# Probability-value products in two places of a head group instead of three, with new slots for every unit

### Which function is being tuned?

```python
h = layernorm(x) * (1 + ca) + sa
q, k, v = (h @ Wq, h @ Wk, h @ Wv)            # 16 heads, 16 numbers each
scores = where(causal, q @ k.T / sqrt(8), -inf)
probs = softmax(scores)
x = x + ga * ((probs @ v) @ Wo)
h = layernorm(x) * (1 + cb) + sb
xr = mu_r * h + (1 - mu_r) * h_prev; xk = mu_k * h + (1 - mu_k) * h_prev
x = x + gb * (sigmoid(xr @ W_r.T) * (relu(xk @ W_k.T) ** 2 @ W_v.T))
```

### Which lines change?

The products of a group are issued at two places, blocks 0 and 1 in slot 40 and blocks 2 and 3 in slot 44, where they were issued in slots 36, 40 and 44. The chain of shifts on GpSimd, the four masks and the copy of the product to SBUF have slots of their own, and the tables have other slots for most units. No instruction is added or taken away, and no buffer changes.

```diff
@@ -33,39 +33,42 @@
 
 LAG = 24
 MT_AT = 16
-SHIFT_AT = 18
-PV_AT = (36, 40, 44)
-COPY_AT = 45
+SHIFT_AT = 17
+PV_BLOCKS = ((0, 1), (2, 3))
+PV_AT = (40, 44)
+CHAIN_AT = 10
+MASK_AT = (31, 35, 36, 40)
+COPY_AT = 44
 OT_AT = 47
 
 PE_AT = {
-    "HT": (-45,), "Q0": (-41, -39), "K0": (-31, -29), "Q1": (-23, -22), "K1": (-10, -9),
-    "V0": (10, 13), "V1": (34, 37), "OB0": (63,), "OB1": (89,), "WO": (93, 94, 97, 98),
-    "H2T": (110,), "KT": (117, 118), "R": (123, 125), "KV": (127, 129),
+    "HT": (-45,), "Q0": (-42, -39), "K0": (-31, -30), "Q1": (-23, -21), "K1": (-10, -9), "V0": (9, 10),
+    "V1": (29, 32), "OB0": (63,), "OB1": (88,), "WO": (93, 94, 94, 98), "H2T": (110,), "KT": (117, 117),
+    "R": (123, 127), "KV": (130, 133),
 }
 ACT_AT = {
-    "HT": -44, "Q0": -38, "Q0_mid": -36, "K0": -28, "K0_mid": -26, "Q1": -21, "Q1_mid": -19,
-    "K1": -8, "K1_mid": -6, "V0": 14, "V1": 38, "OB0": 64, "OB1": 90, "H2T": 111,
-    "half_k": 112, "half_r": 114, "KT": 119, "R": 126,
+    "HT": -44, "Q0": -39, "Q0_mid": -36, "K0": -29, "K0_mid": -24, "Q1": -21, "Q1_mid": -15, "K1": -9,
+    "K1_mid": -8, "V0": 10, "V1": 36, "OB0": 64, "OB1": 91, "H2T": 111, "half_k": 112, "half_r": 114, "KT": 118,
+    "R": 126,
 }
 DVE_AT = {
-    "stats_a": -56, "stats_b": -55, "aggr": -54, "norm_a": -50, "norm_b": -49,
-    "Q0": -37, "K0": -27, "Q1": -20, "K1": -7, "x1": 99, "stats1_a": 100, "stats1_b": 101,
-    "aggr1": 102, "norm1_a": 105, "norm1_b": 106, "mix_k": 114, "mix_r": 116, "KV": 130,
+    "stats_a": -55, "stats_b": -54, "aggr": -53, "norm_a": -50, "norm_b": -48, "Q0": -37, "K0": -28, "Q1": -20,
+    "K1": -9, "x1": 99, "stats1_a": 100, "stats1_b": 101, "aggr1": 102, "norm1_a": 104, "norm1_b": 105,
+    "mix_k": 113, "mix_r": 120, "KV": 132,
 }
 POOL_AT = {
-    "std": -53, "std1": 103,
-    "Q0": -35, "K0": -25, "Q1": -18, "K1": -5, "wo": 58, "wv": 84, "square": 120, "y": 131,
+    "std": -52, "std1": 104, "Q0": -38, "K0": -26, "Q1": -17, "K1": -7, "wo": 57, "wv": 84, "square": 122,
+    "y": 136,
 }
 SP_AT = {
-    "x": -92, "save_Q0": -29, "save_K0": -22, "save_Q1": -16, "stack_0": -12, "save_K1": -4, "stack_1": 0,
-    "stack_2": 12, "stack_3": 24, "x_res": 56, "store": 134,
+    "x": -94, "save_Q0": -29, "save_K0": -23, "save_Q1": -13, "stack_0": -11, "save_K1": 1, "stack_1": 1,
+    "stack_2": 16, "stack_3": 22, "x_res": 57, "store": 137,
 }
 
 GATE_AT = 20
 GATES = 4
 SPARE_UNITS = tuple(PE_AT)
-LAST_SLOT = 136
+LAST_SLOT = 137
 
 P1_BLOCKS = (((3, 0),), ((2, 0),), ((0, 0), (1, P)))
 P2_BLOCKS = (((0, 0),), ((1, 0),), ((2, 0), (3, 2 * P)))
@@ -528,7 +531,7 @@
                     shift_turn(group_due(MT_AT, S))
                 if group_due(OT_AT, S) is not None:
                     out_turn(group_due(OT_AT, S))
-                for off, kbs in zip(PV_AT, ((0,), (1,), (2, 3))):
+                for off, kbs in zip(PV_AT, PV_BLOCKS):
                     if group_due(off, S) is not None:
                         pv_blocks(group_due(off, S), kbs)
                 for u, b, piece in due(PE_AT, S):
@@ -942,9 +945,9 @@
             inverse_std(0, 1)
             low_part("K1", 0)
             for S in range(END + 1):
-                if group_due(SLOTS, S) is not None:
-                    shift_rows(group_due(SLOTS, S))
-                for kb, off in enumerate((LAG + 5, LAG + 9, LAG + 13, LAG + 13)):
+                if group_due(CHAIN_AT, S) is not None:
+                    shift_rows(group_due(CHAIN_AT, S))
+                for kb, off in enumerate(MASK_AT):
                     if group_due(off, S) is not None:
                         mask_probs(group_due(off, S), kb)
                 for what, b, _ in due(POOL_AT, S):
```

### What does the profiler show before the change?

The page is one execution under the profiler, slowest core; times in us unless marked ns, Lnnn a source line. Parts: engine busy times, 40 slices in busy tenths (PEclk is TensorE's granted clock), DMA queues, the critical chain, the costliest instruction groups (busy, mean ns, idle before and its releaser), DMA issues. The chain is left out here.

```text
span 434.3 us, 9270 instructions
## 1 busy us (share of the span) xinstructions
PE 379.7 (87%) x2924; PEld 224.4 (52%) x2924; DVE 349.2 (80%) x1362; ACT 288.0 (66%) x598; POOL 198.9 (46%) x393
## 2 busy tenths in 40 slices
PE   3577898999999998999899998999999989998834
PEld 3445434545555554565456554555556544653424
DVE  3687898788988898989988898989998898863323
ACT  1413776767687776877697768777787758677512
POOL 4123444355546455455435654555645443545320
PEclk9969999999999999999999999999999999999986
DMA  3495635462644554553536364453355431200000
GB/s 132 96 223 170 219 130 149 139 202 92 189 152 143 178 138 133 166 177 128 143 124 206 114 178 138 152 186 119 127 174 177 146 112 57 82 3 28 0 24 24
DMA packets 47354, 57.20 MB, mean 132 GB/s; under 512 B 4251, under 2 KB 41163, under 8 KB 47307
## 3 DMA queue, kind: packets, MB, share of 16 engines
q1 hardware_dynamic: 46603, 55.77, 40.6%
q10 hardware_dynamic: 704, 0.86, 1.0%
HBM read 28.91 MB, written 25.69 MB: 126 GB/s over the span
## 5 line engine op out<-in xcount | busy, mean ns | idle before, releaser
L710 DVE CUSTOM_DVE_ANT_0 sq<-sq,causal 128x256 f32<-128x256 f32 (+3 forms) x512 | 242.0, 511 | 40.2 <-PE sq L401 31.8
L549 ACT ACTIVATE probs<-st 128x384 f32<-128x384 f32 (+1 forms) x384 | 197.6, 530 | 88.5 <-PE st L369 85.5
L401 PE MATMUL sq<-k_stack,q_stack 96*128 96x256 bf16 (+3 forms) x512 | 134.7, 306 | 17.4 <-DVE max_row L710 6.6
L369 PE MATMUL st<-q_stack,k_stack 99*128 99x128 bf16 (+3 forms) x512 | 132.7, 300 | 7.7 <-ACT probs L549 4.9
L885 POOL TENSOR_SCALAR_AFFINE_SELECT probs<-probs 128x512 f32<-128x512 f32 x128 | 80.1, 643 | 48.2 <-ACT probs L549 47.7
L401 PEld LDWEIGHTS sq<-k_stack,q_stack 96*128 96x128 bf16 x512 | 47.5, 98 | 86.1 <-DVE max_row L710 30.9
L425 PE MATMUL po<-probs,v_ones 128*32 128x512 f32 (+3 forms) x1024 | 88.8, 442 | 0.0
L710 DVE DVE_READ_ACCUMULATOR2_ANT max_row<- 128x1 f32 x512 | 71.6, 140 | 0.0
L369 PEld LDWEIGHTS st<-q_stack,k_stack 99*128 99x128 bf16 x512 | 47.4, 98 | 35.1 <-ACT probs L549 23.1
L897 POOL TENSOR_TENSOR parts<-rest,parts 128x512 bf16<-128x512 f32 x30 | 34.9, 1162 | 46.6 <-ACT parts L606 46.5
L459 PE MATMUL spare<-hT,w_qk 128*128 128x256 f32 x116 | 36.3, 397 | 1.0 <-ACT hT L578 1.0
(11 more groups left out here) (84 smaller groups left out, 418.0 us busy)
## 6 DMA issues: line engine op xcount, KB each, us to landing
stacks_dram<-parts SPq DMA_DIRECT2D x30, 384.0 KB, 3.0
q_stack<-stacks_dram SPq DMA_DIRECT2D x30, 384.0 KB
k_stack<-stacks_dram SPq DMA_DIRECT2D x30, 384.0 KB
stacks_dram<-parts SPq DMA_DIRECT2D x30, 256.0 KB, 3.1
stacks_dram<-parts SPq DMA_DIRECT2D x30, 128.0 KB, 3.0
x_in<-in_x_dram SPq DMA_DIRECT2D x8, 256.0 KB, 8.7
x_res<-in_x_dram SPq DMA_DIRECT2D x8, 256.0 KB, 6.6
out_dram<-y SPq DMA_DIRECT2D x8, 256.0 KB, 7.8
```

Of the source, the lines that this page charges most:

```text
L369: last = nc.tensor.matmul(st_bank[n % ST][:, at:at + N - kb * P], lhsT=k_stack[0:SHIFTED, pg, h, kb * P:(kb + 1) * P], rhs=q_stack[0:SHIFT ...
L401: last = nc.tensor.matmul(sq_bank[n % SQ][:, at:end], lhsT=q_stack[0:STACK, g, h, qb * P:(qb + 1) * P], rhs=k_stack[0:STACK, g, h, 0:(qb + ...
L549: nc.scalar.activation(probs[:, gg % 2, h, lo:hi], st_bank[n % ST][:, 0:hi - lo], ACT.Exp, scale=SCALE).then_inc(st_read, 1)
L710: last = nc.vector.tensor_tensor_reduce(out=row, in0=row, in1=causal[:, N - (qb + 1) * P:N], scale=1.0, scalar=LOWEST, op0=ALU.add, op1=AL ...
```

### What were the times without the change?

| what | value |
|---|---|
| time, median of 3 runs | 438.43 us (437.91 to 439.93) |
| the profiled execution | 436.2 us |
| span of its profile | 434.3 us |
| TensorE matmuls (PE) | 379.7 us busy, 87% |
| VectorE (DVE) | 349.2 us busy, 80% |
| ScalarE (ACT) | 288.0 us busy, 66% |
| GpSimd (POOL) | 198.9 us busy, 46% |
| mean granted TensorE clock | 0.975 |

### Faster or slower?

Slower: a run takes 0.64% more time than it did.

| what | before | after |
|---|---|---|
| median of 20 runs | 438.31 us (434.79 to 444.68) | 440.37 us (438.22 to 444.77) |
| ratio after to before | | 1.0064, 95% interval 1.0033 to 1.0095 |
| span of the profiled execution | 434.3 us | 438.6 us |

The change made the kernel slower by 0.64%, some 2 to 3 us. The profiled executions differ by 4.3 us, more than the medians do, so a single profile is used here for causes and the medians for sizes.

A forecast was written before the change was run, and what follows sets the result against it. TensorE, busy 47.09 of 50 us, was taken to set the time, plus waits in which it and VectorE both stand still. 438.4 - 3 (joining) - 2.5 (stack) + 1 (longer burst) gave about 434 us, range 427 to 441.

The forecast's parts named there:

- net gain of 2 us: Products in two places: 3 us counted for joining blocks 0 and 1, against 1 us charged for the longer burst.
- Joining blocks 0 and 1: Products of each group: one burst fewer in each of 32 groups, 6 us at most, 3 us counted for overlap.
- fixed part: Start and drain of each product burst on TensorE, estimated at some 0.19 us whatever its columns.
- The longer burst: Joined products: about 1.9 us without a score tile, VectorE living on three banks and ScalarE on two; 1 us charged.
- strongest rival: Long burst: ScalarE and VectorE run dry, ScalarE waits for TensorE units; 0.3 us per group, near 443 us; slower 0.20.
- K1's rounding steps move ahead: Steps one to two slots earlier, so K1's save leaves sooner and the stack queued behind it comes sooner; 2.5 us back.
- the order on the queue stays: Transfer queue: order unchanged, the stack's transfer still behind K1's save; no size of its own.
- Start and tail keep their order and should not move: Kernel's beginning and end: order unchanged, no change of time expected.
- The second mask behind the chain of shifts: GpSimd: the mask now follows the chain but is needed only at the later place; no cost counted.
- the earlier copy: Copy of the result one slot earlier: fills a hole of ScalarE and costs nothing.

### Why was the prediction wrong?

The forecast was 434 us (427 to 441), a gain. Measured were 440.37 us against 438.31 us, ratio 1.0064 (1.0033 to 1.0095), a loss. That the time still lay in the range is luck: two costs of 17.3 us together, the first of which the forecast had as a net gain of 2 us and the second not at all, met gains of 14.9 us of which it had named 2.5.

**The main cause of the outcome.** Two parts of the change cost 17.3 us together (17.7 by the ratios): the products in two places instead of three, and ScalarE's second rounding step of Q1 four slots later. The other slots of the change give back 14.9 us. The rest is the loss of 2 to 3 us. With both parts undone, products in three places and ScalarE's second rounding step of Q1 four slots earlier, the changed kernel took 423.07 us (before in the same session: 437.93). With the products in two places and that step still early it took 433.52 us: 10.45 us for the two places (9.9 by the ratios). With the step late as well it is the change, 440.37 us: 6.85 us more (7.8 by the ratios). The late step with three places was not run, so how the 17.3 us divide holds for this order of undoing alone.

**Joining blocks 0 and 1 was to save one fixed part in each of 32 groups, 3 us.** This step failed. The fixed part is real, 1.71 us for the joined burst where the two took 1.92, though only 0.13 us of it shows at the start of the next tile. But block 0's burst had been nearly free: it stood at the head of a group, where TensorE waits for VectorE to free banks of 512-column tiles. With the burst gone from there, TensorE waits instead; put four slots later, it delays tiles that VectorE and ScalarE need. In one group the stretch from the first tile to the first score tile behind the burst took 6.03 us with two places and 5.16 with three. The forecast took the engine's average (TensorE 47.09 of 50 us busy) for the limit at every slot. In the kernel before, the same move alone cost 1.9 us (440.32, ratio 1.0038, 1.0009 to 1.0066), so its sign doesn't hang on the new slots, but its size does.

**The longer burst was to leave VectorE and ScalarE dry, for 1 us.** They do run dry: in the whole program VectorE waits 33.3 us before its 384-column tiles with two places and 12.3 with three, and ScalarE 80.8 and 68.2 us for score tiles. The mechanism was right and the term mis-sized: it measured 10.45 us net of the fixed part saved, 0.33 us a group. The forecast's strongest rival had that price, 0.3 us a group and an end near 443 us, for two causes: the dry engines, and ScalarE waiting for R's units of TensorE. The second is small in the traces: before its read of R ScalarE waited 3.6 us in all before the change, 6.6 us after, and 5.1 us in the kernel that took 423.07 us.

**K1's rounding steps move ahead, so the stack behind K1's save was to come sooner, 2.5 us back.** Half right. The late second stacks of a batch (five waits of 0.51 to 1.83 us before) are gone from the trace, and K1's save does leave sooner: in the fifth batch's case at 200.07 us, 4.60 us ahead of the normalisation at 204.67, where before it left at 202.06, 1.18 us ahead of the one at 203.24. No run put K1's steps back alone, so the 2.5 us were not measured. But the forecast looked at K1 alone. In the table of ScalarE's slots the second rounding step of Q1 moved from slot -19 to -15; GpSimd and the queue of transfers stand behind it. Its save left at 52.65 us instead of 49.89, and the first stack of six of seven batches was waited for, 6.22 us in all, with the TensorE clock at half level behind the longest. With that slot alone put back no load of a stack from DRAM was waited for and the kernel took 433.52 us, 6.85 us less. The forecast said that the order on the queue stays, and it does; what changed was when the queue's waits end.

**"Start and tail keep their order and should not move."** Wrong by a little. VectorE's second mixture step now stood behind the last but one normalisation, and a TensorE piece waited 1.56 us for it with the last products behind; with that step put back, too, the kernel took 432.13 us instead of 433.52.

**The second mask behind the chain of shifts and the earlier copy were to cost nothing.** Not run by themselves. The traces of the changed kernel have little against it: between 60 and 380 us TensorE's products wait 0.2 us for a mask, and ScalarE's copy waits for the products in 11 groups, 3.8 us in all, where it waited once before, 0.7 us. Both are still in the kernel that took 423.07 us. Putting all group slots back at once gave 457.71 us; in that trace GpSimd stood idle 75.9 us for ScalarE's rounding steps.

What stays open is which of the other slots give the 14.9 us. The traces bear out a part: in the 423.07 us kernel VectorE waits 20.7 us for score tiles between 60 and 380 us (26.2 before), and TensorE's waits for stacks add up to 1.0 us (6.35 before). Which slots make these waits shorter no run shows.

### What carries over to other kernels?

An engine that is 94% busy is not the limit in every slot. Before moving a piece of its work, read at that very place who waits for whom: work that stands where its engine would wait for another is nearly free, and the same work a few slots on may cost its full length and starve the others (here 10.45 us for 32 moves, each of which saves at most 0.21 us of fixed cost).

In a change of many slots, follow each chain from its first producer to the transfer at its end. A step that moves later on one in-order engine holds up every engine and queue that waits behind it; one number here was worth 6.85 us. If a wait is found at a new place after a change, look for a new cause, even if the total is the same.

### What did the runs show that was not expected?

The total of TensorE's waits for stacks was nearly equal before and after (6.35 and 6.22 us), and yet putting back one slot took the whole sum away and 6.85 us of time. In the changed kernel waits at the first tile of a group came through to later groups at about their full length: 2.85 us became 3.02, 0.91 became 0.80, 0.93 became 0.83, 0.64 became 0.54 and 0.70 became 0.64.

Behind the wait of 2.85 us the granted TensorE clock was 0.67 over 5 us; around the waits of 0.9 us in the same trace it was 1.00. The low clock itself cost little there, the difference of 3.02 us being close to the wait.

The same slot, made late in the kernel before, cost 2.4 us, and in the changed kernel 6.85 us; the same move of the products cost 1.9 us and 10.45 us. What a slot costs depends on the slots around it.
